# Softmax shift rows of an attention chunk sent through device memory by GpSimd's transfers, in place of TensorE spreads and ScalarE copies

### What does this kernel compute?

```python
h = jnp.maximum(_layernorm(x, axis=-1), 0.0)
...
h = inp @ W
Wh1 = h @ a[:F_out, :]
Wh2 = h @ a[F_out:, :]
e = jax.nn.leaky_relu(Wh1 + Wh2.T, ALPHA)
mask = adj > 0
attention = jax.nn.softmax(jnp.where(mask, e, NEG_INF), axis=1)
negative_attention = -jax.nn.softmax(jnp.where(mask, -e, NEG_INF), axis=1)
h_prime = attention @ inp
h_prime_negative = negative_attention @ inp
h_prime_double = jnp.concatenate([h_prime, h_prime_negative], axis=1)
new_h_prime = h_prime_double @ wtrans
return jax.nn.elu(new_h_prime)
...
x = x + _L3_gnn_ref(h, adj, ...)
```

### What does the change do?

GpSimd's queue now stores the shift columns of a chunk to a tensor in device memory (128 partitions x 8 words, each 4 bytes at its own address), and then loads each half (512 words) back into `AB`, broadcast to 128 partitions (256 KB written). The positive row's load waits until the old positive row has been used, the negative row's until the chunk before has used its row. VectorE waits for the loads at steps 0 and 8. Fifteen of the sixteen spreads and copies go; chunk 0's positive row is still spread and copied. TensorE's waits for PSUM banks now stand at steps 0 and 8. `pool` is GpSimd, `pe` TensorE, `act` ScalarE, `dve` VectorE.

```diff
--- before.py
+++ after.py
@@ -61,6 +61,7 @@
     hs = nc.dram_tensor("h_spill", (NC, P, TPC, F), f32).ap()
     ts = nc.dram_tensor("t_spill", (N,), f32).ap()
     us = nc.dram_tensor("u_spill", (N,), f32).ap()
+    shift_rows = nc.dram_tensor("shift_rows", (NC, 2 * CH), f32).ap()
 
     def chunk_rows(t, c):
 
@@ -254,6 +255,7 @@
         row_in = [sem(f"row_in{h}") for h in range(2)]
         row_used = sem("row_used")
         cc_ready, ab_ps_ready, ab_ready = sem("cc_ready"), sem("ab_ps_ready"), sem("ab_ready")
+        shift_out, shift_in = sem("shift_out"), [sem(f"shift_in{s}") for s in range(2)]
         mask_ready, edge_ready, shifted = sem("mask_ready"), sem("edge_ready"), sem("shifted")
         lin_ready, p_ready, p_used = sem("lin_ready"), sem("p_ready"), sem("p_used")
         rz_ready, att_evac = sem("rz_ready"), sem("att_evac")
@@ -676,6 +678,26 @@
             pool.wait_ge(row_used, 8)
             nc.gpsimd.memset(Yb[:, :, :, F:YW], 1.0).then_inc(ones_set, 1)
 
+            def store_shifts(c):
+
+                pool.wait_ge(cc_ready, c + 1)
+                nc.gpsimd.dma_start(shift_rows.rearrange("c (k p) -> c p k", p=P)[c, :, :],
+                                    ccol[:, 2:4, :].rearrange("p s t -> p (s t)"), allow_slow_non_contiguous=True).then_inc(shift_out, 16)
+
+            def load_shifts(c, s):
+
+                pool.wait_ge(shift_out, 16 * (c + 1))
+                wait(pool, shifted, c * QPC - QPH * (1 - s))
+                nc.gpsimd.dma_start(AB[:, 2 * s + 1, :], shift_rows[c, s * CH:(s + 1) * CH].partition_broadcast(P))\
+                  .then_inc(shift_in[s], 16)
+
+            store_shifts(0)
+            load_shifts(0, 1)
+            for c in range(1, NC):
+                store_shifts(c)
+                load_shifts(c, 0)
+                load_shifts(c, 1)
+
 
         @block.scalar
         def _(act):
@@ -890,11 +912,6 @@
             for c in range(5, EARLY):
                 ht_copy(c)
 
-            def rows_copy(s, n):
-
-                act.wait_ge(ab_ps_ready, n)
-                copy(AB[:, 2 * s + 1, :], ps[:, 4 * s + 1, :]).then_inc(ab_ready, 1)
-
             def mask_exponents(c, g):
 
                 act.wait_ge(mask_in[g % 2], (c * (NC // 2) + (g // 2 + 1)) * 16)
@@ -961,13 +978,8 @@
                     nc.scalar.activation(slots, slots, ACT.Exp, scale=1.0 if k < QPH else -1.0).then_inc(p_ready, 1)
                     if k == 3 and not first:
                         averages(c - 1, 1)
-                    if k == 6:
-                        wait(act, lin_ready, c * QPC)
-                        rows_copy(1, c * 2 + 2)
                     if k == QPH + 3:
                         averages(c, 0)
-                    if k == QPC - 2 and not last:
-                        rows_copy(0, c * 2 + 3)
                     if k + 2 < QPC:
                         scores(c, k + 2)
                     elif not last:
@@ -1434,10 +1446,11 @@
             def shifts(c, ch):
 
                 vM, vm, s_p, s_n, l_p, l_n = (ccol[:, 4:5, :], ccol[:, 5:6, :], ccol[:, 4:5, :], ccol[:, 5:6, :],
-                                              ccol[:, 1:2, :], ccol[:, 3:4, :])
+                                              ccol[:, 2:3, :], ccol[:, 3:4, :])
                 u = uv_sb[:, c * TPC:(c + 1) * TPC, 0:1].rearrange("p t a -> p a t")
                 dve.wait_ge(row_used, c * 4 * TPC + 4 * TPC)
-                dve.wait_ge(ab_ps_ready, c * 2) if not (isinstance(c, int) and c == 0) else None
+                wait(dve, ab_ps_ready, min(c, 1))
+                wait(dve, shift_out, 16 * c)
                 nc.vector.tensor_tensor(vM, tmx[:, :, 0:1].rearrange("p t a -> p a t"),
                                         tmx[:, :, 1:2].rearrange("p t a -> p a t"), ALU.max)
                 ch.link(nc.vector.tensor_tensor(vm, tmn[:, :, 0:1].rearrange("p t a -> p a t"),
@@ -1497,8 +1510,10 @@
                     slots = quads[k % RING]
                     if k == SHIFT and not last:
                         shifts(c + 1, ch)
-                    if q == 0:
-                        dve.wait_ge(ab_ready, c * 2 + (s + 1))
+                    if k == 0 and first:
+                        dve.wait_ge(ab_ready, 1)
+                    elif q == 0:
+                        dve.wait_ge(shift_in[s], 16 * (c + s))
                     found = searches(c, k, first, last)
                     for c_m, m in found:
                         if m % 2 == 0:
@@ -1793,28 +1808,20 @@
                              start=(k == 0), stop=(k == FB - 1), skip_group_check=True)
                 ins.then_inc(y_ps_ready, 1)
 
-            def spread_shift(s, c):
-
+            def spread_first_shift():
+
+                pe.wait_ge(cc_ready, 1)
                 for t in range(TPC):
-                    ins = spread(ps[:, 4 * s + 1, t * P:(t + 1) * P], ccol[:, 2 * s + 1, t:t + 1])
+                    ins = spread(ps[:, 1, t * P:(t + 1) * P], ccol[:, 2, t:t + 1])
                 ins.then_inc(ab_ps_ready, 1)
 
-            def spread_rows(s, c):
-
-                pe.wait_ge(cc_ready, c + 1)
-                if c > 0:
-                    pe.wait_ge(att_evac, c * 2 * TPC + TPC * (s - 1))
-                spread_shift(s, c)
-
-            def att_chunk(c, last):
+            def att_chunk(c):
                 for k in range(QPC):
                     s, q = k // QPH, k % QPH
-                    if q == 0:
-                        pe.wait_ge(ab_ready, c * 2 + (s + 1))
-                    if k == 4:
-                        spread_rows(1, c)
-                    if k == QPH + 4 and not last:
-                        spread_rows(0, c + 1)
+                    if q == 0 and c > 0:
+                        pe.wait_ge(att_evac, c * 2 * TPC - TPC * (1 - s))
+                    elif q == 0:
+                        pe.wait_ge(ab_ready, 1)
                     pe.wait_ge(p_ready, c * QPC + k + 1)
                     for jj in range(QD):
                         j = q * QD + jj
@@ -1848,17 +1855,14 @@
             transposed(NC - 1)
             for j in range(16, 24):
                 projected(j)
-            pe.wait_ge(cc_ready, 1)
-            spread_shift(0, 0)
+            spread_first_shift()
             for j in range(24, NT):
                 projected(j)
             pe.wait_ge(ones_set, 1)
             pe.wait_ge(ht_evac, NC)
             pe.wait_ge(y_evac, NT)
-            att_chunk(0, False)
-            for c in range(1, NC - 1):
-                att_chunk(c, False)
-            att_chunk(NC - 1, True)
+            for c in range(NC):
+                att_chunk(c)
 
 
 def kernel(x, adj, L0_gnn_weightr, L0_gnn_weightd, L0_gnn_bias, L1_gnn_W1, L1_gnn_W2, L2_gnn_W, L2_gnn_b,
```

### What does the profiler show before the change?

One profiled execution on the slowest core, in us unless ns is written; L12 is line 12 of the kernel. 1 busy time (PEld: TensorE's weight loads), 2 busy tenths in 40 slices (PEclk: granted clock), 3 DMA queues, 4 the chain that ended last, 5 costly groups with the idle time before them and its releaser, 6 DMA issues.

```text
span 2089.6 us, 25853 instructions
## 1 busy us (share of the span) xinstructions
PE 2035.6 (97%) x10420; PEld 1477.7 (71%) x10420; DVE 1326.6 (63%) x2040; ACT 1010.2 (48%) x1333; POOL 53.6 (3%) x88
## 2 busy tenths in 40 slices
PE   5999999999999999999999999999999999999998
PEld 4888875555545555554555588888888888888887
DVE  7855440101044232343548899999999999999774
ACT  7765440000021010101104679797877788787973
POOL 0010430000000000000000000000000000000000
PEclk9999999999999999999999999999999999999999
DMA  9997351101222132301157546344444435361200
GB/s 383 399 350 266 122 199 44 38 24 41 81 51 81 41 81 81 119 31 61 59 118 300 169 161 221 127 181 146 181 146 167 177 141 185 115 233 66 101 21 11
DMA packets 102392, 288.24 MB, mean 138 GB/s; under 512 B 45184, under 2 KB 52096, under 8 KB 85760
## 3 DMA queue, kind: packets, MB, share of 16 engines
q1 hardware_dynamic: 95888, 274.52, 37.6%
q10 hardware_dynamic: 6384, 12.06, 1.6%
HBM read 245.11 MB, written 33.06 MB: 133 GB/s over the span
## 4 chain that ended last, share of the span: by engine, by line
PE 92%; DVE 3%; DMA 3%; ACT 1%; issue 1%; SPq 0%; POOL 0%; DVEq 0%; ACTq 0%
PE ps L1822 41%; PE ps L1733 32%; PE ps L1593 9%; PE ps L1750 7%; PE ps L1792 2%; DMA work<-in_adj_t 1%; DMA feat<-in_adj 1%; DMA big<-in_adj_t 1%; PE ps L1671 0%; DVE acc L1117 0%; ACT big L683 0%; PE ps L1699 0%; DVE feat L1426 0%; DVE stat L1163 0%; DVE feat L1175 0%
## 5 line engine op out<-in xcount | busy, mean ns | idle before, releaser
L1733 PE MATMUL ps<-big,feat 128*128 128x512 fp8e4 x3072 | 669.2, 380 | 4.2 <-DVE feat L1246 4.2
L1733 PEld LDWEIGHTS ps<-big,feat 128*128 128x128 f16 x3072 | 300.7, 98 | 366.5 <-DVE feat L1246 5.2
L1822 PE MATMUL ps<-big,work 128*128 128x257 f32 x2048 | 451.9, 382 | 5.3 <-ACT work L961 5.3
L1822 PE MATMUL ps<-big 128*128 128x257 f32 x2048 | 449.3, 380 | 1.1 <-ACT big L961 1.1
L1822 PEld LDWEIGHTS ps<-big,work 128*128 128x128 f32 x2048 | 389.8, 191 | 60.8 <-issue 4.8
L1822 PEld LDWEIGHTS ps<-big 128*128 128x128 f32 x2048 | 389.1, 190 | 56.0 <-ACT big L961 1.5
L1593 PE MATMUL ps<-feat,big 128*128 128x256 f16 x2048 | 224.8, 273 | 0.0
L1593 PEld LDWEIGHTS ps<-feat,big 128*128 128x128 fp8e4 x2048 | 199.7, 98 | 23.7
L683 ACT ACTIVATE big<-big 128x2048 bf16<-128x2048 f32 (+1 forms) x124 | 182.5, 1489 | 13.8 <-DMA big<-in_adj_t 13.6
L953 ACT ACTIVATE big<-feat,uv_sb 128x512 f32<-128x512 f32 x256 | 163.2, 710 | 15.7 <-PE ps L1822 15.7
L688 ACT ACTIVATE ln<-ln 128x4 f32<-128x4 f32 x24 | 4.9, 205 | 338.8 <-DVE ln L1057 338.8
(11 more groups left out here) (165 smaller groups left out, 1331.4 us busy)
## 6 DMA issues: line engine op xcount, KB each, us to landing
big<-in_adj_t SPq DMA_DIRECT2D x64, 1024.0 KB, 4.9
feat<-in_adj SPq DMA_DIRECT2D x56, 1024.0 KB, 6.9
big<-in_adj_t SPq DMA_DIRECT2D x80, 512.0 KB, 10.2
feat<-h_spill SPq DMA_DIRECT2D x31, 512.0 KB, 4.2
work<-in_adj_t SPq DMA_DIRECT2D x27, 512.0 KB, 7.8
x_spill<-work SPq DMA_DIRECT2D x24, 512.0 KB, 2.7
h_spill<-work SPq DMA_DIRECT2D x24, 512.0 KB, 3.6
feat<-in_adj_t SPq DMA_DIRECT2D x21, 512.0 KB, 9.8
```

Source lines behind the costliest of these rows:

```text
L1733: ins = mm(ps[:, bank + f, :], parts[:, j, h, f * P:(f + 1) * P], adj_units[:, c, j, :], start=(fresh and h == 0), stop=(end and h == 1), ...
L1822: ins = mm(ps[:, 4 * s + t, 0:YW], quads[k % RING][:, jj, t * P:(t + 1) * P], Yb[:, j, s, :], start=(j == 0), stop=(j == NT - 1), skip_gro ...
```

### What were the times without the change?

| | before |
|---|---|
| time, median of 3 runs | 2091.73 us (2091.61 to 2093.78) |
| profiled execution, own time | 2091.36 us |
| its span | 2089.6 us |
| TensorE matmul, busy | 2035.6 us, 97% |
| VectorE, busy | 1326.6 us, 63% |
| ScalarE, busy | 1010.2 us, 48% |
| GpSimd, busy | 53.6 us, 3% |
| chain that ended last, TensorE's share | 92% |
| of it the attention's matmuls, L1822 | 41% |
| L1426 and L1430, one search by VectorE | 2.29 us |
| chunk 2 (1380 to 1495 us): busy TensorE, VectorE, ScalarE of 115 us | 115.00, 114.42, 93.86 us |
| last chunk (1955 to 2070 us): the same | 115.00, 74.91, 79.70 us |

### What happened to the run time?

The edit cost 1.9% of the run time.

| | before | after |
|---|---|---|
| time, median | 2092.8 us (2091.61 to 2093.78) | 2131.91 us (2129.09 to 2134.31) |
| span of the profiled execution | 2089.6 us | 2130.0 us |
| TensorE waits for the exponentials, attention | 6.4 us | 36.9 us |
| VectorE waits for row loads, attention | 4.4 us | 46.5 us |

The changed kernel is slower, by a ratio of 1.019 with a 95% interval of 1.0179 to 1.0201, about 39 us. The range ended at 2096.5 us.

The account below looks back on a forecast made before the run. TensorE's chain of waits and its feed by VectorE and ScalarE, at nearly one pace, were taken to bound the attention. 2091.7 - 3.2 (spreads) + 1.0 (start) = 2089.5 us, range 2086.3 to 2096.5 us.

Parts of the forecast that it names:

- VectorE and ScalarE feed TensorE at nearly its own pace: Attention, chunks 1 to 5: the exponential of step 12 moves 111.60 us a chunk, TensorE's chain takes 111.84 us.
- The fifteen spreads bring 3.2 us of their 6.6: TensorE, attention: removing 15 spreads of 0.44 us gains 1.90 us up to chunk 5 and 1.32 us in chunks 6 and 7.
- the lead of 0.93 us: Chunk 1, step 12: the exponential ends at 1381.16 us, TensorE begins on it at 1382.09 us, which limits the gain.
- The first store and broadcast cost 1 us at the start: Start of the attention: both fall near the row load of 11.81 us; 1 us more, which VectorE can't win back.
- Later loads have 33 us, enough: After the start, from step 11 to the next step 0: 33 us for the loads, called enough; no cost counted.
- The other side: Each chunk: packets and broadcasts delay row loads, or GpSimd slows VectorE; 1 us a chunk, about 2099 us; slower, chance 0.23.

### Why was the prediction wrong?

The prediction was 2089.5 us, no change by 0.2%, with a range of 2086.3 to 2096.5 us; the kernel took 2131.9 us.

**The main cause.** The store of the shift columns goes to device memory as 1,024 pieces of 4 bytes, one for each word, and these 4 KB land only 9.3 to 10.8 us after their issue. Until then the 16 DMA engines were 66% busy and moved 24 GB/s. The row load of 1 MB that VectorE needs at step 13 of each chunk falls into it and lands after 14.4 us in place of 8.3 (chunk 1), so that VectorE waits 6.1 us in each of six chunks, and 5.6 us more at the start of the attention. The kernel before with the store alone added, read by nobody, took 2120.9 us against 2091.3; with the same 4 KB as 256 pieces of 16 bytes it took 2091.3 us; with the 1,024 pieces moved to a place where the row loads have time it took 2091.4 us. So 29.6 us of the loss of 39.1 come from the small pieces meeting that load. The other 9.5 us (11.0 between the two kernels measured directly) appear only in the whole change, where a broadcast load follows the store beside a row load that is already late. The broadcast loads alone took 2091.7 us, but there the one of step 11 had landed before the row was asked for. How this part divides between the broadcasts and the rest of the change was not isolated; the six waits grow by 10.6 us.

**What stays open.** How the pieces hold a load up is not shown. The store's own packets took 5.6% of the engines' time while it was under way; the loads' took 60.8%, at 3.4 us for a packet in place of 0.3. So packets of the loads that had begun took long; the engines were not filled by the packets of the store. The run with 256 pieces changed number, size and neighbourhood of the pieces together, so which of them counts is open too.

The Trainium skill, DMA: Bandwidth & Descriptors, Rules for kernel authors, says that a strided last dimension is lowered to one descriptor for each element. The trace of the kernel with its stores on ScalarE's queue agrees: one store is 1,040 packets there, 1,024 for the words and 16 more. What such a store costs is in the runs: 9.7 us to land with 1,024 pieces, 2.1 us with 256 of the same bytes.

**Step by step.**

- *VectorE and ScalarE feed TensorE at nearly its own pace, 111.60 against 111.84 us a chunk.* Right, and it is why the loss is so large: a wait of VectorE can't be won back. After the change the exponential of step 12 moves from 1390.90 us in chunk 1 to 1861.55 us in chunk 5, 117.66 us a chunk, 6.06 more, which is the wait of 6.1 us in full.
- *The fifteen spreads bring 3.2 us of their 6.6.* The spreads are gone, but the gain could not show: TensorE waits 36.9 us for the exponentials, where it waited 6.4. No run had the spreads off without the scattered store at VectorE's full pace, so 3.2 us is neither shown nor refuted. The prediction counted three spreads gone by step 12 of chunk 1; it is four, at steps 4 and 12 of chunks 0 and 1. The sum stays the same, as the lead of 0.93 us was the smaller limit either way.
- *The first store and broadcast cost 1 us at the start.* The place was right and the size wrong: 5.6 us. The row load there took 16.4 us in place of 11.8. The estimate counted 256 KB beside 1 MB, bytes, and left the 1,024 pieces out.
- *Later loads have 33 us, enough, so behind the start the transfers cost nothing.* This is the step that failed: they cost 36.6 us in six waits. It is true of the shift rows, for which VectorE never waits, but it asked only whether the new data come in time, not what the transfer does to the others on the same engines. The row load of step 12 had 8.3 us (asked for at 1381.7, needed at 1390.0) for a landing of 8.3 us before: nothing to spare.
- *The other side: small packets and broadcasts delay the row loads, 1 us a chunk, about 2099 us.* This is the mechanism that came true, at six times the size: 6.1 us a chunk. Its second half, that GpSimd's work slows VectorE, did not happen: the subtraction takes 2,283 ns in the median after and 2,287 before. A hint of the price stood in the trace of before. SyncE's queue there stores two times 512 words, each to its own address, just before the row load that took 11.81 us (in the second line us from issue to landing, min/median/max):

```profile
L435 SPq DMA_DIRECT2D u_spill<-uv_sb x2: 433/470/507, 1172.4 to 1172.9; - x2
...
DMA to landing us min/median/max: 9.6/10.1/10.7
```

What made the end: the extra waits of VectorE sum to 5.6 + 36.6 = 42.2 us, and TensorE began its last unbroken run 39.3 us later than before. The difference of 2.9 us is, within 0.1 us, the lead that the exponentials had over TensorE there: the one of step 13 in chunk 5 ended at 1833.6 us, and TensorE began on it at 1836.4. 1.1 us came on top in that run.

**Which queue issues it does not matter.** With the stores of seven chunks on ScalarE's queue the kernel took 2129.1 us (a single run), and the store landed after 10.2 us on either. The Trainium skill, DMA: Bandwidth & Descriptors, Issuing engines are not separate DMA queues, says that transfers started by ScalarE, SyncE or GpSimd all run on the same 16 DMA engines and interleave; this run agrees.

### What carries over to other kernels?

Price a DMA by its pieces and by what else is on the engines, not by its bytes: 4 KB in 4-byte pieces took as long as a load of 1 MB and nearly stopped one, while loads of 256 KB in 2 KB pieces cost nothing where they met no urgent row. Before a transfer is added, look for the loads that are used the moment they land (issue, landing and first use in the timeline) and keep it away from them, or lay the words so that a few stand together. When two engines run at one pace, a wait put on the one that feeds shows in full (6.1 us a wait, 6.06 us a chunk); that work taken off the other is worth little is argued here and not shown.

### What did the runs show of the hardware beyond that?

- VectorE's fp32 subtraction of 128x2048 took about 3,980 ns when one operand was read with a stride of 16 bytes, and 2,283 ns in the same kernel when it was contiguous: with this layout the kernel took 2252.8 us, and the smaller number of pieces was more than paid for. The Trainium skill, SBUF — State Buffer, Door 1: The DMA port swizzle, says that SBUF has 16-byte lines and that each access that crosses to a new one pays; the 1.7 times measured here go the same way.
- TensorE's clock fell after it had stood. Two stretches of the changed kernel, from the end of a wait of 3.56 us on, and then the next 13.5 us (the granted clock is the third figure from the right):

```profile
1404.80:1413.50 8.70, 8.68 (x32) 7.32 (x33) 8.70 (x6) 8.25 (x10) 0.54 (x1) 0.80 0.41 137
1413.50:1427.00 13.50, 13.50 (x64) 11.80 (x64) 13.50 (x9) 12.59 (x14) 0.00 (x0) 1.00 0.66 243
```

A mean of 0.80 is a mixture of the levels of 1.2 and 2.4 GHz: a step of 32 matmuls took 8.7 us in place of 6.9, and then the clock was whole again. In the middle chunks this hid behind VectorE's pace; after the last wait it was on the path, 245.2 us for the 1,120 matmuls, where at the pace of before (55.48 us for 256) they would take 242.7.
